# Regrouping an attention kernel's tiles (4, 6, 10, 12 to 4, 4, 8, 16) and reordering the preparation of its groups

**Trace summary.** The page is one execution under the profiler, slowest core; times in us unless marked ns, Lnnn a source line. Parts: engine busy times, 40 slices in busy tenths (PEclk is TensorE's granted clock), DMA queues, the critical chain, the costliest instruction groups (busy, mean ns, idle before and its releaser), DMA issues.

```text
span 79.2 us, 749 instructions; the slowest of 8 cores (78.3 to 79.2 us)
## 1 busy us (share of the span) xinstructions
PE 57.6 (73%) x205; PEld 19.8 (25%) x205; DVE 55.4 (70%) x116; ACT 40.3 (51%) x79; POOL 5.5 (7%) x15
## 2 busy tenths in 40 slices
PE   3999701578995589979898799999697995960000
PEld 1432000334431113413232334432121420320000
DVE  3051897900999129998299999789999999208840
ACT  3302000926999974396744296776386737620100
POOL 4030750000000000000000000000000000000050
PEclk9999999999999999999999999999999999999655
DMA  0898999899999999910000000000000000000001
GB/s 0 222 182 142 224 168 112 152 195 187 200 180 118 136 180 217 164 20 8 4 0 0 0 0 0 0 0 0 0 0 0 0 0 0 0 0 0 0 0 66
DMA packets 1891, 5.70 MB, mean 72 GB/s; under 512 B 288, under 2 KB 672, under 8 KB 1888
## 3 DMA queue, kind: packets, MB, share of 16 engines
q0 software_dynamic: 864, 4.19, 32.4%
q1 hardware_dynamic: 944, 1.34, 7.7%
q10 hardware_dynamic: 80, 0.13, 0.5%
HBM read 9.73 MB, written 0.13 MB: 124 GB/s over the span
## 4 chain that ended last, share of the span: by engine, by line
issue 82%; DMA 8%; POOL 3%; POOLq 2%; SPq 1%; DVE 1%; DVEq 0%
DMA ent<-ent_rows 8%; POOL adj L253 3%; POOLq L72 2%; SPq L233 1%; SPq L231 1%; DVE y_out L432 1%; DVEq L431 0%
## 5 line engine op out<-in xcount | busy, mean ns | idle before, releaser
L589 PE MATMUL numer<-prob,ent 128*65 128x512 f32 x64 | 31.6, 602 | 5.6 <-ACT prob L480 5.4
L480 ACT ACTIVATE prob<-z,s_bias 128x512 f32<-128x512 f32 x32 | 22.0, 719 | 12.7 <-DVE z L384 12.7
L384 DVE SCALAR_TENSOR_TENSOR z<-s_row,s_kink,m_wall 128x512 f32<-128x512 f32 x32 | 22.6, 745 | 0.3
L589 PEld LDWEIGHTS numer<-prob,ent 128*65 128x65 f32 x64 | 7.4, 136 | 20.0 <-ACT prob L480 14.9
L440 ACT ACTIVATE thermo<-steps_row,s_next 128x128 bf16<-128x128 bf16 x28 | 8.4, 392 | 5.9 <-DVE s_next L354 5.9
L305 DVE TENSOR_TENSOR m_wall<-m_row,wall 128x2048 bf16<-128x2048 bf16 (+1 forms) x10 | 10.1, 1006 | 0.1
L547 PE MATMUL absent<-wall,thermo 128*128 128x512 bf16 x32 | 8.8, 411 | 1.2 <-DVE wall L286 1.2
L298 DVE TENSOR_TENSOR m_row<-s1p,low_row 128x512 bf16<-128x512 f32 x4 | 2.8, 689 | 8.8 <-ACT low_row L453 7.0
L506 PE MATMUL turned<-ent,ones 128*128 128x512 f32 x8 | 6.7, 983 | 0.0
L257 POOL TENSOR_TENSOR rstd<-var,half 128x4 f32<-128x4 f32 x1 | 1.1, 1142 | 64.4 <-DVE var L427 64.4
L286 DVE TENSOR_SCALAR wall<-adj 128x3072 bf16<-128x3072 bf16 (+1 forms) x6 | 5.2, 864 | 0.0
(11 more groups left out here) (73 smaller groups left out, 38.3 us busy)
## 6 DMA issues: line engine op xcount, KB each, us to landing
adj<-adj_t POOLq DMA_DIRECT2D x4, 768.0 KB, 19.2
adj<-adj_t POOLq DMA_DIRECT2D x2, 512.0 KB, 10.1
ent<-ent_rows SPq DMA_DIRECT2D x2, 325.0 KB, 6.7
ent<-ent_rows SPq DMA_DIRECT2D x1, 260.0 KB, 3.5
ent<-ent_rows SPq DMA_DIRECT2D x1, 130.0 KB, 7.0
xt<-x_t ACTq DMA_DIRECT2D x1, 128.0 KB, 2.8
xr<-x_rows SPq DMA_DIRECT2D x1, 128.0 KB, 9.8
out<-y_out SPq DMA_DIRECT2D x1, 128.0 KB, 1.7
```

The lines of the kernel that those rows point to most:

```text
L384: nc.vector.scalar_tensor_tensor(out=z[:, t % ZR, :], in0=s1_row[:, :], scalar=s2_kink[:, t:t + 1], in1=m_wall[:, t % YR, :], op0=ALU.max, ...
L480: nc.scalar.activation(prob[:, t, :], z[:, t % ZR, :], ACT.Exp, bias=s2_bias[:, t:t + 1]).then_inc(prob_made, 1)
L589: mm = nc.tensor.matmul(numer[g % 2][0:FE, :], ent[:, t, :], prob[:, t, :], start=t == START[g], stop=t == START[g + 1] - 1)
```

**Old kernel.**

- time, median of 3: 81.29 us (81.19 to 81.32)
- profiled execution: its time, its span: 81.17 us, 79.2 us
- spans of the 8 cores: 78.3 to 79.2 us
- TensorE (PE) busy: 57.6 us, 73%
- VectorE (DVE) busy: 55.4 us, 70%
- ScalarE (ACT) busy: 40.3 us, 51%
- GpSimd (POOL) busy: 5.5 us, 7%

**Task.**

```python
Wh = item_embs @ W
We = entity_embs @ W
scores = (Wh @ a1)[:, None] + (We @ a2)[None, :]
e = jnp.where(scores > 0, scores, 0.2 * scores)
e = jnp.where(adj > 0, e, NEG_BIG)
attention = jax.nn.softmax(e, axis=1)          # 4096 x 4096
h = jax.nn.elu(attention @ entity_embs + x)    # 4096 x 64
return layernorm(x + h)
```

**Change tried.** The groups become 4, 4, 8 and 16 tiles, the adj loads 4, 4, 4, 4, 8, 8, and m_wall is made in thirteen chunks instead of ten. VectorE builds the walls of loads 0 and 1 ahead of the loop, and TensorE counts both there. ScalarE makes reached of group 1 ahead of the loop, and its low_row behind the first prob. Of ScalarE's 28 thermo rows, eight stand ahead of the first reached, four behind the second, and sixteen in the loop. Entity sums 1 and 2 move from behind the first level row to either side of the spread of end; entity sum 3 stands behind the counts of load 1.

```diff
-GROUPS = (4, 6, 10, 12)
-LOADS = (4, 6, 4, 6, 6, 6)
+GROUPS = (4, 4, 8, 16)
+LOADS = (4, 4, 4, 4, 8, 8)
+CHUNKS = (2, 2, 2, 2, 2, 2, 4, 2, 2, 4, 4, 2, 2)
-WALL_SLOT = (-1, 0, 4, 6, 11, 13)
-LEV_SLOT = (0, 2, 8, 15)
-MAX_SLOT = (0, 4, 10, 19)
-REACH_SLOT = (-1, -1, 4, 12)
+WALL_SLOT = (-1, -1, 1, 4, 9, 12)
+LEV_SLOT = (0, 0, 6, 14)
+MAX_SLOT = (0, 3, 8, 15)
+REACH_SLOT = (-1, -1, 1, 12)
+THERMO_SLOT = (-3, -3, -3, -3, -3, -3, -3, -3, -2, -2, -2, -2, 0, 1, 2, 3, 4, 5, 6, 7, 8, 8, 9, 9, 10, 10, 11, 11)
-CHUNKS = (2, 2, 2, 4, 2, 4, 4, 4, 4, 4)
...
 @block.vector
             for t in range(OWN):
                 lay_levels(t)
-            for v in range(NL):
-                if WALL_SLOT[v] < 0:
-                    build_walls(v)
+            build_walls(0)
             total_reach(0)
...
             nc.vector.tensor_scalar(s2_bias[:, :], s2[:, :], half_width[:, :], None, ALU.add).then_inc(s2_bias_made, 1)
+            build_walls(1)
+            total_reach(1)
...
-                        if v in LAST_LOAD[1:]:
+                        if v in LAST_LOAD[2:]:
                             total_reach(LAST_LOAD.index(v))
...
 @block.scalar
-            for t in range(START[1], START[2]):
-                lay_levels(t)
+            for n, at in enumerate(THERMO_SLOT):
+                if at == -3:
+                    lay_levels(OWN + n)
             find_reached(0)
             act.wait_ge(lows_made, 2)
             make_low(0)
-            for t in range(START[2], TILES):
-                lay_levels(t)
+            find_reached(1)
+            for n, at in enumerate(THERMO_SLOT):
+                if at == -2:
+                    lay_levels(OWN + n)
             act.wait_ge(s2_bias_made, 1)
             for t in range(TILES):
...
+                if t == 0:
+                    make_low(1)
+                for n, at in enumerate(THERMO_SLOT):
+                    if at == t:
+                        lay_levels(OWN + n)
                 for g in range(1, G):
-                    if t == count_slot(LAST_LOAD[g]):
+                    if g >= 2 and t == count_slot(LAST_LOAD[g]):
                         find_reached(g)
                         make_low(g)
...
 @block.tensor
             add_entities(0)
+            add_entities(1)
             pe.wait_ge(end_made, 1)
             pe.wait_ge(ident_bf_made, 1)
             nc.tensor.matmul(lev[:, 0:P], end[:, 0:1].to_broadcast([P, P]), ident_bf[:, :], start=True, stop=True).then_inc(end_spread, 1)
+            add_entities(2)
...
             count_all(0)
-            for v in range(NL):
-                if WALL_SLOT[v] < 0:
-                    count_levels(v)
+            count_levels(0)
             count_all(1)
             level_row(0)
-            for n in range(1, TILES // PER):
-                add_entities(n)
+            count_levels(1)
+            add_entities(3)
```

**Effect.** Faster: a run takes 2.5% less time than it did.

| | before | after |
|---|---|---|
| time, median of 4 | 81.27 us (81.19 to 81.32) | 79.33 us (79.09 to 79.66) |
| ratio, 95% interval | | 0.9752 (0.9722 to 0.9783) |
| profiled execution: its time, its span | 81.17, 79.2 us | 79.21, 77.1 us |
| spans of the 8 cores | 78.3 to 79.2 us | 75.6 to 77.1 us |

A forecast was written before the change was run, and what follows sets the result against it. VectorE was taken to set the pace from the first z on. The terms 3.1 + 0.8 + 0.1 + 0.2 + 0.3 - 3.0 = 1.5, less some 0.4, gave 1.1 us gained: 80.2 us, range 79.0 to 81.4.

The forecast's parts named there:

- The second wait, 3.1 us off: VectorE's wait before the second group's row maximum: low_row should be ready when z 3 is due, so 3.11 us go.
- The first maximum 0.8 us earlier by faster counts: TensorE's first four counts, with entity sums just ahead, run at the faster rate; first maximum about 0.8 us earlier.
- The extra wall ahead of the first maximum: VectorE's extra wall before the first maximum costs nothing there; adj load 1 should land near 16.2 us.
- The new wait of the fourth group, 3.0 us: Before the fourth maximum: two z, 1.4 us, cover a chain of about 4.5 us, so a new wait of 3.0.
- The third wait, 0.1 us off: Before the third group's maximum: VectorE still waits about 1.7 us, with 1.79 before; 0.1 in the sum.
- VectorE's own work, 0.2 us less: VectorE's work changes little: about 0.7 less of wall, 0.5 more of m_wall; 0.2 in the sum.
- 0.4 us more for thermo rows in the loop: Sixteen thermo rows in ScalarE's loop cost some 0.4 us, taken off the summed gain.
- 0.3 us at the end: At the end of the kernel: the last chunks of two leave TensorE less backlog, 0.3 us.
- the walls in the loop: Part of VectorE's own work: about 0.7 us less of wall.
- The m_wall chunks: Part of VectorE's own work: 0.5 us more of m_wall, as chunks of two cost 0.69 and of four 1.22.
- The way to slower: TensorE at its slower rate, third entity sum holding up first counts, plus group four's wait: 81.7 us; slower 0.17.

**Why the prediction was right in direction and range, and low in size.**

**The main cause.** The kernel became 1.94 us faster because VectorE no longer waits 3.11 us for the second group's row maximum. A new wait of 3.00 us ahead of the fourth maximum took almost as much back, and smaller savings, summed up below, make up for it; with that new wait removed, the time is 0.9526 of before. The second wait came mostly from 22 thermo rows, 6.52 us of ScalarE's order, ahead of the first prob. With only these rows spread in the kernel before, the wait fell to 1.35 us and the time to 0.9802 of before, against 0.9752 for the whole change. With the rows put back in one run in the changed kernel, the wait was 4.39 us and the time 1.0445 of before. The 1.35 us that the spread alone left went with the regrouping and the early counts together, which no run took apart; against the rows spread alone the time moved only from 0.9802 to 0.9752, with overlapping intervals.

**The second wait, 3.1 us off.** Right: it is gone, and the second row maximum starts at 24.12 us without a wait. But the prediction credited only ScalarE's order and the early counts. The entity sums were needed too: with them put back behind the first counts in the changed kernel, they held TensorE from 20.28 to 24.68 us on the slowest core, VectorE waited 1.94 us, and the time was 1.0028 of before.

**The first maximum 0.8 us earlier by faster counts.** With entity sums just ahead, the first four counts were to run at TensorE's faster rate. This step failed. On the slowest core the four counts took 1.89 us as before, and from the start of end to the first maximum were 7.49 us against 7.54. The faster rate was there but did not last on that core: the early sums do run at it, two halves in 1.08 us at 12.29, and then the granted clock falls. Windows of the slowest core (7) after, in the columns bounds, length, PE busy, instructions, granted clock, DMA share, GB/s:

```profile
12.20:14.20 2.00, 1.34 (x5) 1.00 1.06 170
14.20:15.00 0.80, 0.48 (x3) 0.52 0.93 133
15.00:17.00 2.00, 1.90 (x8) 0.50 1.02 143
...
19.00:21.00 2.00, 2.00 (x5) 0.50 1.00 187
21.00:23.00 2.00, 1.72 (x13) 0.98 1.10 169
```

And core 3 of the same execution, its windows, then its counts and its first maximum in the timeline:

```profile
11.00:12.20 1.20, 1.20 (x4) 1.00 0.94 137
...
15.00:17.00 2.00, 1.19 (x10) 1.00 1.01 171
```

```profile
14.74 1.04 PE L558 MATMUL absent<-wall,thermo 128*128 128x512 bf16 x4 [0.42 <-DVE wall L287]
...
18.04 0.69 DVE L299 TENSOR_TENSOR m_row<-s1p,low_row 128x512 bf16<-128x512 f32 x1 [1.36 <-ACT low_row L454]
```

Core 3 kept the 2.4 GHz level: its counts took 1.04 us, its first maximum came 6.46 us after the start of end, and its span is 75.6 us. Core 7 had idled from 11.1 to about 12.2 us, where core 3 worked through, and it was at 1.2 GHz from about 14.2 to 21 us. That gap alone does not decide it: core 5 idled 1.09 us there as well and fell back only after its first counts. Why a core falls when it does was not shown. Three cores got 0.9 to 1.1 us in the first maximum: core 3, which never fell back, and cores 1 and 5, which fell only after their first counts. Core 0 got 0.3, the other four under 0.1, and the time is the slowest core's. The extra wall ahead of the first maximum cost nothing, as forecast: it waited for its adj load until 16.59 us on core 7, and VectorE then still waited 2.11 us for low_row.

**The new wait of the fourth group, 3.0 us.** Right: 3.00, because only two z stand between the last wall and the maximum. That the digit fits is partly luck: from the end of the 8-tile wall to low_row's end the chain took 4.31 us against 4.5 forecast, and the maximum started 0.09 us behind it. With the last two walls moved from slots 9 and 12 to 8 and 10 that wait disappeared, and the time fell to 0.9526 of before, where the change as made has 0.9752: 1.8 us better.

**The third wait, 0.1 us off.** Right: 1.65 against 1.79.

**Nothing set down for the sums of the second group.** The prediction left out the 0.81 us that VectorE waited for them before. They are now turned at 44.75 us, while VectorE waits for the fourth maximum anyway. This term is the largest that was missed; it came back as 0.58 us when the fourth wait was taken away.

**VectorE's own work, 0.2 us less; 0.4 us more for thermo rows in the loop; 0.3 us at the end.** From the first maximum to the end of the last z VectorE needed 48.19 us before and 46.46 after. Less the waits there (5.71 and 4.65) it worked 42.48 and 41.81: 0.67 less, not 0.2. Counted from start to start, the walls in the loop give 0.60 of it (4.07 us before, 3.47 after), where 0.7 was forecast. The m_wall chunks take back 0.27, not 0.5: the instruction behind an add starts before the add ends, and two tiles take 0.61 us from start to start, four 1.13. The remaining 0.34 was not taken apart. The 0.4 shows in no wait of its own: the one thermo row ahead of the third group's reached, 0.39 us at 30.05, lies inside the third wait of 1.65 us, for which 1.7 was forecast. The tail gave 0.20 us, not 0.3: from the last z to TensorE's last sum 2.48 us before, 2.28 after.

**The sum, as measured in the profiles.** Second wait 3.11, third 0.14, sums of the second group 0.81, work 0.67, tail 0.20, first maximum 0.05, an earlier start of end on the slowest core 0.20; less 3.00 for the fourth wait: 2.18, against 2.1 in the spans. The prediction's 1.1 us was low by the 0.81, by 0.47 of work and by the 0.4, and by the 0.2 of an earlier start, and high by the 0.75 of the first counts and by 0.1 at the end. That it came out inside its range owes something to these errors running against each other.

**The way to slower.** The prediction named a TensorE fallen back to its slower rate, with the third entity sum holding up the first counts, and the new fourth wait together, 81.7 us. TensorE did fall back on seven cores, on five of them by the first counts, and the fourth wait came. But the third entity sum ran before the fall, from 12.29 to 13.37 us on the slowest core, and held nothing up, and the second maximum had no wait, so the kernel was still faster.

**What to carry to other kernels.**

Work that is "somewhere ahead" on an engine off the critical path can be the whole of a critical wait: look at what stands in each engine's order ahead of the instruction that releases the bottleneck, and check every engine of that chain. Here spreading ScalarE's rows alone gave 1.6 us, moving TensorE's sums alone lost 0.9 us, and in the changed kernel either of the two put back cost the whole gain or more. When a large wait is removed, list the short waits that it covers and the chain of the next group, with the work that covers it: instructions between the wall and its maximum decide the new wait. A gain that rests on a TensorE rate held across idle gaps should be counted on the slowest core, not on the average one.

**What the runs showed of the hardware.**

The recorded granted clock can show 1.00 where TensorE runs at its lower level. In the kernel before, the windows from 15 to 23 us of the slowest core read 1.00, yet its weight loads there follow one another at 0.43 us:

```profile
15.00:17.00 2.00, 1.65 (x4) 1.00 0.96 189
```

```profile
15.75 0.15 PEld L547 LDWEIGHTS absent<-wall,thermo 128*128 128x128 bf16 x1 [0.27 <-issue]
...
16.18 0.15 PEld L547 LDWEIGHTS absent<-wall,thermo 128*128 128x128 bf16 x1 [0.28 <-issue]
...
16.61 0.15 PEld L536 LDWEIGHTS aux<-wall_bf,thermo 128*128 128x128 bf16 x1 [0.27 <-issue]
```

After the change eight counts take 1.90 us, of which 0.38 is the last one (a single matmul of this shape took 0.38 us), so they follow at (1.90 - 0.38) / 7 = 0.217 us. The Trainium skill, "TensorE: Matmul & The Clock Gate", section "Wait — 56ns, not 53.3ns?", gives a start-to-start of 426.7 ns for 512 columns at 1.2 GHz and 215.7 ns at 2.4; both agree with these rows (0.43 and 0.217 us). In its section "Seeing it yourself" the same page warns that the trace's events of this clock are unreliable on trn2, and this case bears that out. In the kernel with the sums moved ahead and nothing else changed, the six counts took 2.74 us on seven cores; two of these (0 and 5) read 1.00 from 14 to 25 us all the same, and they were the only ones on which all of the sums until then had run at the lower level (four halves in 3.78 us, two more in 2.02 in place of 1.08). So the drop showed only in cores that had risen before. So the spacing of equal matmuls is what to read.

Work moved away from ahead of TensorE's critical steps made a kernel slower. With the entity sums moved ahead of the first counts and nothing else changed, TensorE idled 2.00 us ahead of the second group's counts, and six counts took 2.74 us on seven cores in place of 1.46. That alone did no harm: six of the seven waited 3.11 us for the second maximum, as before. On the slowest core the granted clock stayed at 0.50 until the level row behind the first prob's sums, the wait was 4.36 us, and the kernel took 1.0112 (1.0073 to 1.0152) of the time before. In the three executions that were not profiled one or two cores had a mean granted clock of 0.857 to 0.870 and were the slowest, so the same is likely there, but no trace shows it.
